# The order of two groups of products, and of the two VectorE steps that take them, in a Mamba-2 mixer tile

### What does this kernel compute?

```python
L = jnp.exp(segsum(Ac))
M = jnp.einsum('bcihn,bcjhn->bcijh', Ch, Bh) * jnp.transpose(L, (0, 2, 3, 4, 1))
Y_diag = jnp.einsum('bcijh,bcjhp->bcihp', M, hc)
decay_states = jnp.exp(A_cs[..., -1:] - A_cs)
states = jnp.einsum('bclhn,bhcl,bclhp->bchpn', Bh, decay_states, hc)
...
Y_off = jnp.einsum('bclhn,bchpn,bhcl->bclhp', Ch, prev_states, jnp.exp(A_cs))
y = (Y_diag + Y_off).reshape(b, S, H_M, P_M)[:, :s] + D_res
```

### What does the change do?

On PE the loop of carried products moves ahead of the loop of diagonal products. On DVE the multiplication of `decay_in` by psX moves ahead of the addition of psD. The reload of the mixture tables after the last tile, which writes over the scores, waits for the last diagonal products as well.

```diff
@@ sync, tail @@
                     sp.wait_ge(t_full["X"][1], BASE["X"][1] + PT["X"][1] * TILES)
+                    sp.wait_ge(t_full["D"][1], BASE["D"][1] + PT["D"][1] * TILES)
                     sp.wait_ge(e_ok, TILES)
@@ tensor, tile @@
                 gate(0)
                 gate(1)
                 for b in range(NB):
+                    fill("X", b, 2)
+                    for c in range(NCH - 1):
+                        k = (b * NCH + c + 1) * P
+                        mm = pe.matmul(psX[:, b, c * P:(c + 1) * P], ST[:, b, c], CT[:, k:k + P],
+                                       start=True, stop=True)
+                    mm.then_inc(t_full["X"][b], 1)
+                for b in range(NB):
                     fill("D", b, 0)
...
                     mm.then_inc(t_full["D"][b], 1)
-                for b in range(NB):
-                    fill("X", b, 2)
-                    for c in range(NCH - 1):
-                        k = (b * NCH + c + 1) * P
-                        mm = pe.matmul(psX[:, b, c * P:(c + 1) * P], ST[:, b, c], CT[:, k:k + P],
-                                       start=True, stop=True)
-                    mm.then_inc(t_full["X"][b], 1)
@@ vector, tile @@
-                dve.wait_ge(dh_ok, t + 1)
-                for b in range(NB):
-                    dve.wait_ge(t_full["D"][b], BASE["D"][b] + t + 1)
-                    y = YG[:, bass.ds(s, 1), b * S:(b + 1) * S].rearrange("p a t -> p (a t)")
-                    dve.tensor_tensor(y, y, psD[:, b], ALU.add).then_inc(t_free["D"][b], 1)
                 for b in range(NB):
                     dve.wait_ge(t_full["X"][b], BASE["X"][b] + 3 * t + 3)
                     dve.wait_ge(e_ok, t + 1)
                     dve.tensor_tensor(E[:, b, 1:NCH], E[:, b, 1:NCH],
                                       psX[:, b, 0:(NCH - 1) * P].rearrange("p (c i) -> p c i", c=NCH - 1), ALU.mult
                                       ).then_inc(t_free["X"][b], 1)
+                dve.wait_ge(dh_ok, t + 1)
+                for b in range(NB):
+                    dve.wait_ge(t_full["D"][b], BASE["D"][b] + t + 1)
+                    y = YG[:, bass.ds(s, 1), b * S:(b + 1) * S].rearrange("p a t -> p (a t)")
+                    dve.tensor_tensor(y, y, psD[:, b], ALU.add).then_inc(t_free["D"][b], 1)
```

### What did one profiled run look like?

One profiled execution on the slowest core, in us unless ns is written; L12 is line 12 of the kernel. 1 busy time (PEld: TensorE's weight loads), 2 busy tenths in 40 slices (PEclk: granted clock), 3 DMA queues, 4 the chain that ended last, 5 costly groups with the idle time before them and its releaser, 6 DMA issues.

```text
span 1707.1 us, 35845 instructions
## 1 busy us (share of the span) xinstructions
PE 1629.1 (95%) x9728; PEld 1347.9 (79%) x9728; DVE 1233.5 (72%) x2301; ACT 1093.5 (64%) x2138; POOL 851.7 (50%) x557
## 2 busy tenths in 40 slices
PE   5779999999999999999999999999999999999998
PEld 3668878888788888888788887888888887888776
DVE  7658874788748885588747887488856887478855
ACT  2468862788438882588628884488726885378822
POOL 1327671477506763277614765067632776157720
PEclk9789999999999999999999999999999999999999
DMA  2044420344114440234204440144302442043301
GB/s 106 19 137 126 132 84 13 115 131 130 43 44 126 141 120 13 90 114 147 68 12 125 130 136 27 53 130 129 120 12 90 120 141 68 12 142 114 117 13 50
DMA packets 72536, 155.31 MB, mean 91 GB/s; under 512 B 9376, under 2 KB 25888, under 8 KB 72480
## 3 DMA queue, kind: packets, MB, share of 16 engines
q1 hardware_dynamic: 72480, 154.75, 29.4%
HBM read 152.09 MB, written 2.62 MB: 91 GB/s over the span
## 4 chain that ended last, share of the span: by engine, by line
PE 58%; DVE 26%; issue 9%; ACT 3%; DVEq 2%; DMA 1%; POOL 1%; ACTq 0%; SPq 0%; POOLq 0%
PE psP L441 24%; PE psD L607 17%; DVE hidT L1025 13%; PE psD L577 6%; PE psX L584 4%; DVE scores L1137 4%; DVE hid_dt L1147 3%; PE psX L533 1%; DVE C_T L1025 1%; DVE yg_split L1121 1%; PE psX L625 1%; PE psD L481 1%; PE psR L449 1%; ACT scores L812 1%; PE psP L471 1%
## 5 line engine op out<-in xcount | busy, mean ns | idle before, releaser
L441 PE MATMUL psP<-hT_hi,wt_gate 128*128 128x512 f32 x1024 | 350.9, 404 | 17.4 <-DVE hidT L1025 17.4
L441 PE MATMUL psP<-hT_hi,wt_hid 128*128 128x512 f32 x1024 | 349.9, 403 | 1.5 <-DVE wt_hid L954 1.5
L607 PE MATMUL psD<-wo_hi,yg_split 128*128 128x512 f32 x1024 | 324.6, 392 | 13.6 <-DVE yg_split L1121 6.9
L812 ACT ACTIVATE scores<-scores,neg_cs_tok 128x128 f32<-128x128 f32 x1024 | 319.0, 389 | 0.8
L1025 DVE SCALAR_TENSOR_TENSOR hidT<-psP,conv_w,hidT 128x511 f32<-128x511 f32 (+2 forms) x384 | 286.8, 747 | 27.4 <-ACT hidT L671 4.1
L1320 POOL TENSOR_SCALAR_AFFINE_SELECT scores<-cs_rows 128x1024 f32<-128x1024 f32 x128 | 140.6, 1122 | 286.6 <-PE psD L577 236.0
L1342 POOL TENSOR_TENSOR hid_dt_decay<-hid_dt,decay_tok 128x384 f32<-128x384 f32 x128 | 104.5, 835 | 336.5 <-DVE hid_dt L1147 297.5
L441 PEld LDWEIGHTS psP<-hT_hi,wt_gate 128*128 128x128 f32 x1024 | 193.3, 189 | 81.7 <-DVE hidT L1025 43.7
L788 ACT ACTIVATE yg_split<-yg 128x512 fp32r<-128x512 f32 x128 | 80.4, 629 | 263.1 <-PE psD L607 209.8
L607 PEld LDWEIGHTS psD<-wo_hi,yg_split 128*128 128x128 f32 x1024 | 192.2, 188 | 59.1 <-issue 11.4
L441 PEld LDWEIGHTS psP<-hT_hi,wt_hid 128*128 128x128 f32 x1024 | 192.5, 188 | 39.8 <-issue 1.9
(11 more groups left out here) (156 smaller groups left out, 2838.5 us busy)
## 6 DMA issues: line engine op xcount, KB each, us to landing
cs_rows<-running_sums SPq DMA_DIRECT2D x128, 512.0 KB, 5.5
decay_rows<-running_sums SPq DMA_DIRECT2D x128, 192.0 KB, 3.3
raw_hid<-in_in_proj_t SPq DMA_DIRECT2D x66, 256.0 KB, 2.6
raw_gate<-in_in_proj_t SPq DMA_DIRECT2D x64, 256.0 KB, 5.8
wo_raw<-in_out_proj_t SPq DMA_DIRECT2D x64, 256.0 KB, 2.9
residual<-in_x SPq DMA_DIRECT2D x2, 1024.0 KB, 6.6
raw_b<-in_in_proj_t SPq DMA_DIRECT2D x8, 256.0 KB, 2.7
raw_c<-in_in_proj_t SPq DMA_DIRECT2D x8, 256.0 KB, 2.8
```

Of the source, the lines that this page charges most:

```text
L441: last = pe.matmul(dst, w, h[:, a, cols], start=(n == 0), stop=(n == 3 * KD - 1))
L607: mm = pe.matmul(psD[:, m % 2], y, w[:, kt], start=(hf == 0 and n == 0), stop=(hf == 1 and n == 11))
L812: last_i = act.activation(LM[:, h, b, c], LM[:, h, b, c], ACT.Exp, bias=nct[:, k, bass.ds(2 * t + h, 1)])
```

### How long did it take before?

| what | value |
|---|---|
| time, median of 3 | 1709.72 us (1709.0 to 1709.81) |
| the profiled execution | 1709.04 us, its span 1707.1 us |
| granted TensorE clock | 0.989 |
| busy PE / DVE / ACT / POOL | 95% / 72% / 64% / 50% of the span |
| PE gate projection (L441, wt_gate) idle before, all on DVE hidT L1025 | 17.4 us |
| chain of waits | PE 58%, DVE 26%, issue 9%, ACT 3% |

### What was predicted before the run?

The prediction took a ring through four engines, about 17.1 us, to bound the kernel mid-group. 1.60 + 0.25 - 0.1 = 1.75 us per ring, times 56, gives 98 us; it forecast 1806 us, range 1784 to 1820 us.

### Faster or slower?

Change in run time: +5.7%.

The changed kernel takes 1807.19 us (median of 4 runs, 1806.65 to 1808.15) against 1709.76 us for the kernel before, timed beside it. The ratio is 1.0568, with a 95% interval of 1.0552 to 1.0584: slower by 97.4 us.

The account below looks back on a forecast made before the run.

Parts of the forecast that it names:

- A ring of four engines binds, with almost no slack on TensorE: Mid-group: PE, POOL, ACT and DVE wait on each other in a loop of about 17.1 us, nearly equal to PE's work.
- 1.60 us for the carried products: Between gate projection and end of diagonal products: the moved carried products add 1.60 us before POOL may touch the scores.
- 0.25 us for the states: After the gate projection: PE, ready at 817.76, waits for the first sequence's states until near 817.95; about 0.25 us added.
- the mark that I had set: PE counted as ready for the carried products at 817.76 us, where the diagonal products followed the gate projection before.
- 0.1 us of the delay absorbed ahead of the convolution: Before DVE's convolution: its work on the hidden part ends only just before, so about 0.1 us of delay is absorbed.
- outside them, where I counted nothing: At group ends: the carried part comes free sooner but the states are awaited too; counted as nothing.
- The rival, more slack than one tile shows: ACT's and POOL's waits could shrink, leaving only psX's earlier freeing at eight tails, about 1 us each: some 1702 us; faster 3%.
- both gate projections stalled, as foreseen: On PE: stalls should appear before both gate projections, waiting on DVE's convolution; no size given.

### Why was the prediction right, and where it missed?

**Main cause.** Products of the carried states were put between the gate projection and the diagonal products. GpSimd may write the next tile's masked rows over the scores only when the diagonal products are done, so everything behind that (masked rows, exponentials, first tap, convolution, next gate projection) came later by as much, in each of 56 tiles; a tile went from 17.1 to 18.93 us. It is shown by taking that link out alone: with the masked rows written over their own input, so that GpSimd waits for no product, and the new order kept, the kernel took 1729.3 us instead of 1807.2. The same edit to the old order gained 4.7 us only (1704.3 against 1709.0). With that edit in both, the orders still differ by 25 us. These are the second thing that the order did: TensorE now needs the states as soon as the gate projection ends, which is before VectorE has them, and this wait closes a second ring (convolution, states, both groups of products, transposes, convolution) of 17.45 us. With the states also made 1.3 us earlier, the new order took 1704.0 us, as the old one.

**A ring of four engines binds, with almost no slack on TensorE.** Held. TensorE waited 0.17 us ahead of the gate projection, so its work and the ring closed together: with GpSimd freed of its wait on the old kernel, a tile became only 0.1 us shorter. Every one of the links behind the diagonal products kept its length within 0.01 us after the change, so the delay passed through whole.

**No work is taken out or added, so the cost is where it stands, 1.60 us for the carried products.** Right mechanism, size too large. 1.60 us is the length of their row on the timeline, and it overlaps with what follows; from their start to that of the diagonal products it is 1.53 us, and 1.43 us when the states are ready. The first products also start 0.11 us sooner behind the gate projection (2.86 against 2.97 us). Measured by the kernel in which the states are ready, the order alone made the tile 18.44 - 17.12 = 1.32 us longer.

**0.25 us for the states.** Right mechanism, and right against the mark that I had set: the first product behind the gate projection started 0.27 us later than before (3.24 against 2.97 us). As what the wait costs it is too small by half: with the states made early the tile was 0.49 us shorter (18.93 to 18.44) and the kernel took 1785.7 us. I took the start of the diagonal products in the old order for the moment at which TensorE is ready; the carried ones can start 0.11 us earlier, so their start was put off by 0.38 us, and the first product behind that stall took 0.10 us more. The second sequence's products did not wait.

**0.1 us of the delay absorbed ahead of the convolution.** This step failed. I took VectorE's own previous work, ending 0.02 us before the convolution, to be part of what it waited for. The distance from the first tap to the convolution was 0.93 us both before and after: ScalarE's tap had been the later release all along, and nothing was absorbed. In the kernel where GpSimd waits for no product the tap is early, and the convolution starts 1.20 us after the start of VectorE's work on `hid_dt` instead of 1.31, so in the old kernel VectorE could have started 0.1 us earlier, had the tap been there.

**Sum.** 1.60 + 0.25 - 0.1 = 1.75 us forecast, 1.32 + 0.49 = 1.81 us measured between the two timelines. The first term was 0.28 us too large, the second 0.24 too small and the third 0.1 off; that they nearly cancel is luck. 56 tiles gave 99.9 us inside the groups (98 forecast) and 2.0 us came back outside them, where I counted nothing: 97.4 us in all, 1807.19 us against 1806 forecast. The forecast is also not quite its own sum, since 1709.7 + 98 = 1807.7 us; no term stands for the 1.7 us between.

**The rival, more slack than one tile shows.** It fell. It said that ScalarE's and GpSimd's waits could shrink and take up the delay. Instead GpSimd's 56 waits for the diagonal products grew from 236.0 to 388.2 us in total, and both gate projections stalled, as foreseen (118 waits of TensorE for the convolution instead of 62). Its one true part is the tail, where VectorE's new order frees the finished psum tensor sooner: putting VectorE's old order back under the new TensorE order cost about 6 us more (1813.5 us). With VectorE's new order alone on the old kernel it is the reverse, 1714.3 us against 1709.0.

### What carries over to other kernels?

When an engine looks full and its last wait in a stage is a few tenths of a us, follow the wait around: if it comes back to the same engine, the order of its work is part of a ring, and what is put ahead of the instruction that releases the others costs time, even though the work is the same (here 1.32 us in each of 56 tiles, for twelve products that were only moved ahead). Put first the work whose end frees a buffer that others refill; work whose only reader has slack goes behind it, and work whose inputs come late as well (here another 0.49 us a tile). Take distances from start to start on the timeline, not the lengths of merged rows, and check which of two releases, close to each other, is really the later one before counting slack.

### What did the runs show of the hardware that was not expected?

POOL and DVE slow each other down, and the change moved who meets whom. POOL is GpSimd and DVE is VectorE. The instructions are POOL's pair of masked-row selections, POOL's addition to `yg` and DVE's split of the gate weights, which has two SBUF inputs. With VectorE's new order alone, on the old kernel, the split hardly meets either, and the three take 2.14, 1.84 and 0.69 us. In the kernel before, the split overlaps the addition in part: 2.14, 2.04 and 0.84 us in one tile. In the changed kernel it overlaps the selections, from 867.51 and 867.92 us in one tile: 2.59, 1.83 and 1.23 us. With VectorE's old order put back under TensorE's new one, it meets the addition again, for longer. In that kernel's timeline:

```profile
851.28 2.13 POOL L1321 TENSOR_SCALAR_AFFINE_SELECT scores<-cs_rows 128x1024 f32<-128x1024 f32 x2 [6.11 <-PE psD L585]
...
852.62 1.34 DVE L955 TENSOR_TENSOR wt_gate<-raw_gate,wt_gate 128x512 fp32r<-128x512 f32 x1
...
853.38 2.28 POOL L914 TENSOR_TENSOR yg<-yg,decay_in 128x768 f32 x1
```

The selections are back at 2.13 us, and the addition takes 2.28 us where it takes 1.83 us in the changed kernel. The Trainium skill, "GPSIMD Engine Reference", Specifications, says that GpSimd's SBUF interfaces are shared with VectorE and that instructions of VectorE with two SBUF inputs contend for them; the trace agrees. The lengthening shows in no step of the ring that binds the changed kernel: from the start of the selections to ACT's table load it is 1.24 us and from there to the first tap 3.66 us, before and after. The first selection, which releases ACT, took 1.09 us in both kernels; the lengthening falls on the second one (1.54 us), which had slack.
